# Query and key rows reloaded from DRAM by whole rows: keys in three transfers of 24 rows a quarter, queries as 72 rows from three stored copies

### What is the reference?

```python
q = _lora(x, Wq, Aq, Bq).reshape(B, T, H, dh).transpose(0, 2, 1, 3)
k = _lora(x, Wk, Ak, Bk).reshape(B, T, H, dh).transpose(0, 2, 1, 3)
v = _lora(x, Wv, Av, Bv).reshape(B, T, H, dh).transpose(0, 2, 1, 3)
s = jnp.einsum('bhqd,bhkd->bhqk', q, k) / jnp.sqrt(jnp.float32(dh))
s = s + (slopes[:, None, None] * (i - j))[None]
s = jnp.where(j[None, None] <= i[None, None], s, NEG_INF)
out = jnp.einsum('bhqk,bhkd->bhqd', jax.nn.softmax(s, axis=-1), v)
return out.transpose(0, 2, 1, 3).reshape(B, T, E) @ Wp.T
```

### What was edited?

Key quarters are loaded by three transfers of 24 rows, one for each repeated block, instead of one transfer of 72 rows whose source is broadcast along an outer dimension of 3. Each query part is stored three times instead of once, and the 72 query rows of a tile are loaded by one transfer instead of three broadcast ones, after all nine stores. Semaphores are counted to match. The order in which SyncE issues the stages is the same; per piece it issues 3 stores and 12 loads for keys (3 and 4 before), per tile 9 stores and 1 load for queries (3 and 3 before). The output stores are only moved into functions.

```diff
--- before.py
+++ after.py
@@ -92,7 +92,7 @@
             return c.enter_context(nc.psum_tensor(name, [P, banks * BANK], F32))
 
         QKV_BUFS = 4
-        split_q = nc.dram_tensor("split_q", [QT, PARTS, D, P], BF16, kind="Internal").ap()
+        split_q = nc.dram_tensor("split_q", [QT, PARTS, PARTS, D, P], BF16, kind="Internal").ap()
         split_k = nc.dram_tensor("split_k", [PIECES, PARTS, D, W], BF16, kind="Internal").ap()
 
 
@@ -256,8 +256,8 @@
         st1, ve1_ok, xs1_ok, xs1_T, x1T_ok, v_ps, vg_ok = (sem(n) for n in (
             "st1", "ve1_ok", "xs1_ok", "xs1_T", "x1T_ok", "v_ps", "vg_ok"))
         kq_ps, part1, rest_ok, part2, part3 = (sem(n) for n in ("kq_ps", "part1", "rest_ok", "part2", "part3"))
-        stored_q = [[sem(f"stored_q{i}_{part}") for part in range(PARTS)] for i in range(QT)]
-        stored_k = [[sem(f"stored_k{i}_{part}") for part in range(PARTS)] for i in range(PIECES)]
+        stored_q = [sem(f"stored_q{i}") for i in range(QT)]
+        stored_k = [sem(f"stored_k{i}") for i in range(PIECES)]
         rows_q = [sem(f"rows_q{i}") for i in range(QT)]
         rows_k = [[sem(f"rows_k{i}_{g}") for g in range(NQ)] for i in range(PIECES)]
 
@@ -362,31 +362,27 @@
                          a["q_rows"].bitcast(BF16).rearrange("r h n -> r (h n)")).then_inc(ops_in, 16)
 
 
-            def store_queries(qt):
-                for part, split in enumerate((part1, part2, part3)):
-                    sp.wait_ge(split, 2 * qt + 1)
-                    sp.dma_start(split_q[qt, part], parts_q[:, part, rows_at(qt)]).then_inc(stored_q[qt][part], 16)
-
-            def load_queries(qt):
-                for part in range(PARTS):
-                    sp.wait_ge(stored_q[qt][part], 16)
-                    src = split_q[qt, part].rearrange("(d h) t -> d (h t)", d=HD)
-                    sp.dma_start(qa[part * BLOCK:(part + 1) * BLOCK, qt].rearrange("r h t -> r (h t)"),
-                                 src.unsqueeze(0).broadcast_to([PARTS, HD, H * P])).then_inc(rows_q[qt], 16)
-
-            def store_keys(piece):
-                for part, split in enumerate((part1, part2, part3)):
-                    sp.wait_ge(split, 2 * piece + 2)
-                    sp.dma_start(split_k[piece, part], parts_k[:, piece, part]).then_inc(stored_k[piece][part], 16)
-
-            def load_keys(piece):
-                for part in range(PARTS):
-                    sp.wait_ge(stored_k[piece][part], 16)
-                for g in range(NQ):
-                    heads = slice(g * QUAD, (g + 1) * QUAD)
-                    src = split_k[piece].rearrange("a (d h) t -> (a d) h t", d=HD)[:, heads]
-                    sp.dma_start(ka[0:ROW_ALIBI, piece, heads],
-                                 src.unsqueeze(0).broadcast_to([PARTS, BLOCK, QUAD, W])).then_inc(rows_k[piece][g], 16)
+            def store_query(qt, part):
+                sp.wait_ge((part1, part2, part3)[part], 2 * qt + 1)
+                for copy in range(PARTS):
+                    sp.dma_start(split_q[qt, part, copy], parts_q[:, part, rows_at(qt)]).then_inc(stored_q[qt], 16)
+
+            def load_query(qt):
+                sp.wait_ge(stored_q[qt], 16 * PARTS * PARTS)
+                sp.dma_start(qa[0:ROW_ALIBI, qt].rearrange("r h t -> r (h t)"),
+                             split_q[qt].rearrange("a c (d h) t -> (a c d) (h t)", d=HD)).then_inc(rows_q[qt], 16)
+
+            def store_key(piece, part):
+                sp.wait_ge((part1, part2, part3)[part], 2 * piece + 2)
+                sp.dma_start(split_k[piece, part], parts_k[:, piece, part]).then_inc(stored_k[piece], 16)
+
+            def load_key(piece, g):
+                sp.wait_ge(stored_k[piece], 16 * PARTS)
+                heads = slice(g * QUAD, (g + 1) * QUAD)
+                src = split_k[piece].rearrange("a (d h) t -> (a d) h t", d=HD)[:, heads].rearrange("r h t -> r (h t)")
+                for block in range(PARTS):
+                    dst = ka[block * BLOCK:(block + 1) * BLOCK, piece, heads].rearrange("r h t -> r (h t)")
+                    sp.dma_start(dst, src).then_inc(rows_k[piece][g], 16)
 
             def maxima_rows(oct_):
                 qt, piece, _ = PASSES[oct_ * OCT // H]
@@ -396,22 +392,34 @@
                     sp.dma_start(qa[row + part:row + part + 1, qt, lo:lo + OCT],
                                  mpart[:, oct_ % 2, part, :]).then_inc(m_in[oct_], 16)
 
-            store_queries(0)
-            load_queries(0)
-            store_keys(0)
-            load_keys(0)
-            store_queries(1)
-            load_queries(1)
+            def store_output(qt):
+                sp.wait_ge(y1_ok, qt + 1)
+                sp.dma_start(out_t[:, qt, :], sgy[:, qt, :]).then_inc(out_done, 16)
+
+            def all_stored():
+                sp.wait_ge(out_done, 16 * QT)
+
+            out_t = out.rearrange("(k p) d -> p k d", p=P)
+            for part in range(PARTS):
+                store_query(0, part)
+            load_query(0)
+            for part in range(PARTS):
+                store_key(0, part)
+            for g in range(NQ):
+                load_key(0, g)
+            for part in range(PARTS):
+                store_query(1, part)
+            load_query(1)
             maxima_rows(0)
-            store_keys(1)
-            load_keys(1)
+            for part in range(PARTS):
+                store_key(1, part)
+            for g in range(NQ):
+                load_key(1, g)
             for oct_ in range(1, UNITS // OCT):
                 maxima_rows(oct_)
-            out_t = out.rearrange("(k p) d -> p k d", p=P)
             for qt in range(QT):
-                sp.wait_ge(y1_ok, qt + 1)
-                sp.dma_start(out_t[:, qt, :], sgy[:, qt, :]).then_inc(out_done, 16)
-            sp.wait_ge(out_done, 16 * QT)
+                store_output(qt)
+            all_stored()
 
         @block.vector
         def _(v):
@@ -1161,8 +1169,8 @@
 
                 n, head = u // H, u % H
                 qt, piece, causal = PASSES[n]
-                pe.wait_ge(rows_q[qt], 16 * PARTS)
-                pe.wait_ge(rows_k[piece][head // QUAD], 16)
+                pe.wait_ge(rows_q[qt], 16)
+                pe.wait_ge(rows_k[piece][head // QUAD], 16 * PARTS)
                 pe.wait_ge(ops_in, 16 * OPS)
                 pe.wait_ge(so_ok, len(LIN_GROUPS))
                 pe.wait_ge(part3, Q1 + 1)
```

### What does the profiler show before the change?

How to read it: one execution, slowest core, us unless ns; L and a number is a source line. 1 busy time by engine, 2 the same in 40 slices (tenths; PEclk the granted TensorE clock), 3 DMA queues, 4 the chain that set the end, 5 groups by cost and what they waited for, 6 DMA issues and landing times. The chain is left out here.

```text
span 203.1 us, 3606 instructions; the slowest of 8 cores (196.4 to 203.1 us)
## 1 busy us (share of the span) xinstructions
PE 151.6 (75%) x1101; PEld 102.0 (50%) x1101; DVE 140.2 (69%) x392; ACT 95.2 (47%) x277; POOL 86.5 (43%) x63
## 2 busy tenths in 40 slices
PE   0478995999978988897564753859801998889991
PEld 0224873778746565675223220324501675658880
DVE  2366779699788988887994759765920389897313
ACT  2125430511646374765667531627500368954750
POOL 7359527779999999995911200000000000010000
PEclk9999999699999999999999665585975599999997
DMA  5598000000000000000021121131111000000000
GB/s 117 116 262 202 6 0 0 3 0 0 2 0 3 0 0 3 0 10 6 19 99 28 61 91 78 41 117 36 73 79 49 4 0 5 6 1 3 4 11 18
DMA packets 6134, 7.90 MB, mean 39 GB/s; under 512 B 2239, under 2 KB 4992, under 8 KB 6104
## 3 DMA queue, kind: packets, MB, share of 16 engines
q1 hardware_dynamic: 5540, 7.11, 11.6%
q10 hardware_dynamic: 576, 0.56, 1.5%
HBM read 6.51 MB, written 1.11 MB: 38 GB/s over the span
## 5 line engine op out<-in xcount | busy, mean ns | idle before, releaser
L1820 POOL TENSOR_TENSOR prod<-att,qkv 128x1024 f32<-128x1024 f32 x16 | 37.8, 2383 | 8.9 <-ACT att L1511 8.9
L1093 PE MATMUL p_C<-prod,w_a 128*128 128x256 f32 x128 | 32.0, 395 | 0.3 <-DVE att L534 0.3
L1612 ACT ACTIVATE prod<-p_M 128x386 f32<-128x386 f32 (+1 forms) x42 | 21.1, 534 | 23.2 <-PE p_M L1199 22.4
L1811 POOL TENSOR_TENSOR prod<-qkv 128x1024 f32<-128x1024 f32 x16 | 30.6, 1934 | 1.3 <-DVE qkv L522 1.3
L1170 PE MATMUL p_S<-ka,qa 75*128 75x512 bf16 x48 | 21.1, 447 | 10.4 <-DVE m L716 5.9
L716 DVE CUSTOM_DVE_ANT_0 prod<-p_S,masks 128x512 f32<-128x512 f32 x32 | 21.5, 687 | 8.1 <-PE p_S L1170 7.6
L1093 PEld LDWEIGHTS p_C<-prod,w_a 128*128 128x128 f32 x128 | 24.4, 199 | 4.2 <-issue 1.0
L1838 POOL TENSOR_TENSOR hrstd<-hve,half 128x1 f32<-128x1 f32 x2 | 1.1, 540 | 45.7 <-DVE hve L693 45.7
L550 DVE TENSOR_REDUCE p_B<-prod 128x64 f32<-128x1024 f32 x16 | 19.5, 1216 | 1.1 <-POOL prod L1820 1.1
L1569 ACT ACTIVATE em<-p_M,ge 128x128 f32<-128x128 f32 x64 | 18.4, 502 | 0.9 <-ACT ge L1561 0.9
L1196 PE MATMUL p_M<-masks 128*128 128x386 bf16 x26 | 10.2, 394 | 10.2 <-DMA qa<-mpart 10.2
(11 more groups left out here) (213 smaller groups left out, 299.7 us busy)
## 6 DMA issues: line engine op xcount, KB each, us to landing
ka<-split_k SPq DMA_DIRECT2D x8, 288.0 KB
w_c<-in_w_c SPq DMA_DIRECT2D x1, 768.0 KB
split_k<-parts_k SPq DMA_DIRECT2D x6, 128.0 KB, 2.4
w_b<-in_w_b SPq DMA_DIRECT2D x1, 644.0 KB
qa<-split_q SPq DMA_DIRECT2D x6, 96.0 KB
x_sb<-in_x SPq DMA_DIRECT2D x1, 384.0 KB, 7.7
b_ffn<-in_b_ffn SPq DMA_DIRECT2D x1, 320.0 KB
ka<-in_k_rows SPq DMA_DIRECT2D x1, 288.0 KB
```

The source lines that it names most:

```text
L1093: last = nc.tensor.matmul(c_sc.rearrange("p (h g) -> p h g", g=H), ident, products[:, d], start=(d == 0), stop=(d == HD - 1))
L1612: nc.scalar.activation(pr[:, u % (2 * QUAD), 0:wide], e_bank(u)[:, 0:wide], ACT.Exp).then_inc(e_ok, 1)
L1811: nc.gpsimd.tensor_tensor(dst[:, :, d, :], q[:, :, d].unsqueeze(3).broadcast_to([P, H, HD // 2, H]), k[:, d, :].unsqueeze(1).broadcast_to( ...
L1820: nc.gpsimd.tensor_tensor(prod[:, t % 2, 1, part * HALF:(part + 1) * HALF].rearrange("p (h d g) -> p h d g", g=H, d=HD), w.unsqueeze(2).br ...
```

### How fast was the old version?

| | before |
|---|---|
| median of 3 runs | 207.85 us (204.87 to 207.93) |
| profiled execution, its own time | 205.17 us |
| its span, slowest core (core 3) | 203.1 us |
| spans of the eight cores | 196.4 to 203.1 us |
| busy: PE, PEld, DVE, ACT, POOL | 75%, 50%, 69%, 47%, 43% |
| chain that ended last, DMA | `qa<-mpart` 8%, `ka<-split_k` 6% |
| `ka<-split_k` | 8 transfers, 288 KB each |
| `qa<-split_q` | 6 transfers, 96 KB each |
| `split_k<-parts_k`, `split_q<-parts_q` | 6 of 128 KB, 6 of 32 KB |

### Faster or slower?

Run time went down by 6.5%.

The change is faster. The median went from 207.89 us to 195.28 us (192.59 to 196.84); the ratio of after to before is 0.935, with a 95% interval of 0.914 to 0.957. The ratio leaves out the two longest of the four executions after (196.15 and 196.84 us), in which two cores were granted a mean clock of only 0.81 to 0.83; the median of 195.28 us holds them. Measured again beside other kernels it was 191.88 us against 205.11 us, ratio 0.936 (0.930 to 0.943).

A forecast was written before the change was run, and what follows sets the result against it. Two transfer waits bound the kernel: for the second key quarter and for the second octet's maxima. Some 4.3 us gained at 136, 9 to 10 us in all once the second maxima land, gave 197.5 us, range 192 to 202.

The forecast's parts named there:

- That the loads ran on 3 engines, because of the outer dimension: Key loads that repeat rows by an outer dimension of 3 seem dealt to 3 engines; DMA share 0.20 to 0.24.
- That the maxima rows waited in the queue: The second octet's maxima rows, issued behind four key quarters, wait until the queue is empty: 11.99 us after issue.
- issue time: On SP, 0.9 us for each key load, so twelve take 8 to 11 us; nine query stores are hidden.
- the stall: All engines stop until the second octet's maxima land, at 156.5 before, forecast 147; about 4 us stay as issue time.
- That a quarter lands about 2 us after its last issue: A key quarter lands about 2 us after its last issue, estimated from the 128 KB key store's 1.71 us.
- The first wait: Up to 136: earlier first scores and no second-quarter wait, 2.8 us; first maxima sooner, 1.5 more; some 4.3 us.
- The work behind the stall: The work after the second octet's maxima land keeps its order and its 46 us.
- The other way: Twelve issues cost more than they free, or maxima land no earlier while SP is later: 210 us; chance of slower 0.02.

The follow-up runs named there:

- run 12: Not a follow-up run: the words say that 24 source rows in one even run, as in the change, were loaded by 12 engines.

### Why was the prediction right, and which terms were off?

The main cause of the measured gain, 207.89 us to 195.28 us: a key load whose source repeats along an outer dimension of 3 runs on 3 DMA engines, and the small maxima rows that TensorE waits for stand behind four such loads in SyncE's queue. Without that dimension a load runs on 12 engines. On core 3 the last keys of the second piece landed at 143.38 instead of 155.97, and the maxima rows, right behind them, at 143.94 instead of 156.46. With the key half of the change alone the kernel took 191.54 us against 205.13 us, ratio 0.933; with the query half alone 204.55 us, ratio 0.996.

- **That the loads ran on 3 engines, because of the outer dimension.** Right. Before, the DMA share was 0.19 to 0.20 at 78 to 81 GB/s for as long as only keys loaded, and 3/16 is 0.19; each load raised its semaphore in three steps as its data landed, and after the change in 12. With the whole change kept, but the stored key parts padded apart so that the 24 source rows are 3 groups of 8, the share was 0.19, the rate 79 GB/s and the steps three again, and the kernel took 204.30 us against 205.13 us. The number and size of transfers were those of the change, so they are not the cause. The Trainium skill, page "DMA: Bandwidth & Descriptors", section "Why a DMA increments its semaphore by 16 and not by 1", states that a transfer uses the largest number of engines up to 16 that divides the slowest dimension of both its source and its destination. By that rule the loads had 3 engines before and 12 after; the trace agrees, with 3 and 12 steps at the landing.
- **That the maxima rows waited in the queue.** Right. The kernel before, with the maxima rows of two octets issued from GpSimd's queue and the keys as slow as ever, took 197.30 us against 205.13 us, and the rows landed 4.32 us after their last issue began and not 11.99 us.
- **The step that was mis-sized: issue time.** The prediction gave twelve key issues 8 to 11 us, from 0.9 us for each issue before, and so kept 4 us of the stall. They took 6.24 us, 0.52 us each, and began at 133.20 and not at 134. The waiting exponents therefore began at 143.99 and not at 147 (156.51 before). That is 3 us more than forecast at this point; of the stall, 8.93 us before, 1.35 us was left on core 3, and on the other seven cores no matmul waited. The price was wrong twice: it was a mean that holds one long issue of 1.30 us beside three of 0.69 to 0.75 us, and it was taken from the repeated form with 72 rows, which is not the form that the change issues. With the padded source, also 24 rows but 3 groups, one cost 0.73 us.
- **That a quarter lands about 2 us after its last issue.** Too short, though nothing was lost by it. The four quarters of the second piece landed 2.7, 3.4, 3.9 and 3.9 us after their last issue had ended, and the maxima rows behind them 2.45 us after theirs (143.94 - 141.49). The queue is thus not quite empty when the maxima rows come. The 1.71 us that this estimate starts from holds the issue too, as every transfer time in the chain does.
- **The first wait.** The forecast was 4.3 us won by the first exponents; they began at 132.80 instead of 135.93, 3.1 us. The first unit of scores began at 114.62 instead of 117.28, when the first key quarter had landed, and the wait for the second quarter (1.08 us) went, as forecast. The first maxima rows also landed sooner, 1.79 us after their last issue began and not 3.48 us, but this was not won in full: no transfer wait stands in the chain there any more, and TensorE came straight from two matmuls of the hidden layer that took 1.91 us at the half clock. At the end the first piece is worth less still: with only the second piece's keys loaded fast the kernel took 193.75 us against 205.11 us, 11.4 us of the 13.2 us (205.11 - 191.88) that the whole change won beside it.
- **The work behind the stall keeps its 46 us.** Nearly: 45.4 us (189.4 - 143.99) against 46.6 us on core 3, and 45.4 to 46.2 us against 46.0 to 46.6 us over the eight cores. With only the second piece fast it was 44.5 to 44.9 us; what TensorE was granted in this stretch accounts for such differences, as the last section shows.
- **The other way, 24 rows on few engines or issue that costs more than it frees, 210 us.** It did not happen. The padded source is what that case looks like, and even there the kernel was not slower than before (0.993).

The forecast of 197.5 us was 2.2 us above the measured 195.28 us, and the range of 192 to 202 us holds it. The forecast gain was 10.4 us, slightly more than the 9 to 10 us that its own sum gives, and 12.6 us were measured. That the two times lie so near is in part luck: measured again, the change took 191.88 us beside 205.11 us, a gain of 13.2 us, at a time just below the range.

### What carries over to other kernels?

Read the DMA share while a large load runs alone: a steady 0.19 is 3 of 16 engines, and here a leading dimension of 3 in the source, repeated or only strided, was the reason. Three groups of 8 rows gave 3 engines, the same 24 rows in one even run 12, so look first at the slowest dimension of the access pattern. Then look for what stands behind a slow load in the same queue: here a wait named `qa<-mpart`, a transfer of 2 KB, was the cost of 1.15 MB of keys that TensorE could do without at that point: with the maxima rows on another queue it worked on while keys still loaded. Moving the small transfers to another queue won 4.0%, speeding up the large ones ahead of them won 5.2%, and speeding up those of both pieces won 6.4 to 6.8%.

### What did the runs show of the hardware that was not expected?

- The issue of a DMA on SyncE cost very different times by its form. The single plain load of 72 query rows took 0.32 us, key loads of 24 rows in one even run 0.42 us as the median, the same rows in 3 groups 0.68 us, and 72 rows with a repeated source 0.72 us as the median. Three cheaper issues in place of one still cost more in all, 6.24 us for a piece instead of 3.59 us.
- After the kernel before had stood still from 147.6 to 156.5, TensorE was granted 0.50 (1.2 GHz) for the next 6.5 us though it was busy for 6.49 of them, and 1.00 (2.4 GHz) in the stretch behind. It is not shown that the standstill was the reason, as core 1 of the kernel after had such a stretch without one (windows: 136.0 to 142.7, 142.7 to 149.5):

```profile
136.00:142.70 6.70, 5.71 (x64) 3.36 (x63) 6.07 (x16) 5.68 (x9) 0.00 (x0) 1.00 0.65 158
142.70:149.50 6.80, 6.80 (x65) 4.86 (x66) 3.84 (x9) 2.96 (x6) 0.00 (x0) 0.50 0.03 8
```

- What such a stretch costs can be read among the cores of one execution. When the change was measured again, four cores were granted 1.00 from 136 to past 183 and took 43.9 to 44.4 us from the exponents of the second octet to the end; the four that had a stretch at 0.50 took 45.2 to 46.5 us. With the second piece's loads alone made fast all eight had 1.00 there and took 44.5 to 44.9 us, against 46.0 to 46.6 us before, so that on core 3 10.4 us were won by the time the stall ended (156.51 - 146.15) and 12.1 us in the span (203.1 - 191.0). Why some cores were granted less is open.
